# Building VectorE's weighted one-hot with one comparison per 128 edge records, under a new order of work

## What was changed

The four operations for a group of four windows (match of the node, match of the high part, node times weight, outer product) become one operation for each window: an index from 0 to 124 is compared with a key (high part times 5 plus node) and the match multiplied by the weight. Three new operations for each block of up to 16 windows make the key and a weight that is zero where the record is of another window's node. The ranks, the durations that `schedule` assumes for the two steps, and the order of the units are changed too (all values of `RANKS` but "open", and both tuples of ranks): D1 now comes before G4.

```diff
-UNIT_ORDER = "G0 G1 G2 D0 G3 G4 D1 G5 G6 D2 G7 G8 G9 G10"
+UNIT_ORDER = "G0 G1 G2 D0 G3 D1 G4 G5 G6 D2 G7 G8 G9 G10"
...
-                offer(at("load", i), RANKS["records"], ("records", i), 0.55)
+                offer(at("load", i), RANKS["records"], ("records", i), 0.9)
...
-                      RANKS["onehot"], ("onehot", i), 1.0)
+                      RANKS["onehot"], ("onehot", i), 0.65)
...
 def split_records(i):
...
+                dve.wait_ge(s_split, 4 * i + 4)
+                dve.wait_ge(s_parts, i + 1)
+                dve.scalar_tensor_tensor(out=hi_f[:, c], in0=hi_f[:, c], scalar=float(WIN), in1=wn_f[:, c],
+                                         op0=ALU.mult, op1=ALU.add)
+                dve.scalar_tensor_tensor(out=own_w[:, c], in0=wn_f[:, c], scalar=float(WIN - 1),
+                                         in1=wn_f[:, c], op0=ALU.subtract,
+                                         op1=ALU.mult).then_inc(s_off, 1)
+                dve.wait_ge(s_off, i + 1)
+                dve.scalar_tensor_tensor(out=own_w[:, c], in0=own_w[:, c], scalar=0.0,
+                                         in1=records[:, c, 2].bitcast(F32), op0=ALU.is_le,
+                                         op1=ALU.mult).then_inc(s_keys, 1)
 def onehots(k):
...
-                dve.tensor_tensor(node, iota[:, 0:WIN].unsqueeze(1).to_broadcast([P, n, WIN]),
-                                  wn_f[:, c].unsqueeze(2).to_broadcast([P, n, WIN]),
-                                  ALU.is_equal).then_inc(s_node_hit, 1)
-                dve.tensor_tensor(high, iota[:, 0:HI].unsqueeze(1).to_broadcast([P, n, HI]),
-                                  hi_f[:, c].unsqueeze(2).to_broadcast([P, n, HI]), ALU.is_equal)
-                dve.wait_ge(s_node_hit, k + 1)
-                dve.tensor_tensor(node, node, records[:, c, 2].bitcast(F32).unsqueeze(2).to_broadcast(
-                    [P, n, WIN]), ALU.mult).then_inc(s_node_1h, 1)
-                dve.wait_ge(s_node_1h, k + 1)
-                both = [P, n, HI, WIN]
-                dve.tensor_tensor(high_node[:, r, 0:n, :, :], high.unsqueeze(3).to_broadcast(both),
-                                  node.unsqueeze(2).to_broadcast(both), ALU.mult).then_inc(s_onehot, 1)
+                dve.wait_ge(s_keys, block_of(v, g) + 1)
+                for j in range(n):
+                    last = dve.tensor_scalar(high_node[:, r, j, :], iota[:, 0:HI * WIN],
+                                             hi_f[:, at + j:at + j + 1], own_w[:, at + j:at + j + 1],
+                                             ALU.is_equal, ALU.mult)
+                last.then_inc(s_onehot, 1)
```

More of the change, by code:

```diff
@@ L145 @@
 STATS_BEHIND = 3
-UNIT_ORDER = "G0 G1 G2 D0 G3 G4 D1 G5 G6 D2 G7 G8 G9 G10"
[L150 to L156, removed]
+UNIT_ORDER = "G0 G1 G2 D0 G3 D1 G4 G5 G6 D2 G7 G8 G9 G10"
+RANKS = {"open": 5, "near": 0.11, "behind": 0.52, "dve_behind": 0.49, "act_behind": 0.8, "hurry": 11.85,
+         "batch": -1.18, "rawturn": 12.24, "rawlin": -5.77, "merge": -0.05, "windows": 2.3,
+         "built": 1.44, "rowstd": -8.12, "rawxt": 4.98, "rawout": 2.71, "low": 12.69, "select": 10.3,
+         "select_late": 7.03, "place": 3.68, "records": 4.88, "onehot": 2.77, "rowstats": 0.8,
+         "rowshifts": 12.62}
+BUILD_RANKS = (1.59, -3.16, 0.64)
+MULT_RANKS = (13.19, 8.34, 19.31)
 GATHER_US = 1.285
@@ L467, in build @@
         low_1h = sb("low_1h", [P, RING, GROUP, P])
-        high_1h = sb("high_1h", [P, RING, GROUP, HI])
-        node_1h = sb("node_1h", [P, RING, GROUP, WIN])
-        high_node = sb("high_node", [P, RING, GROUP, HI, WIN])
+        own_w = sb("own_w", [P, N_WINDOWS])
+        high_node = sb("high_node", [P, RING, GROUP, HI * WIN])
         dense = sb("dense", [P, HI, max(WINDOWS) * WIN])
@@ L620, in build @@
         s_parts = sem("s_parts")
-        s_node_hit = sem("s_node_hit")
-        s_node_1h = sem("s_node_1h")
+        s_off = sem("s_off")
+        s_gate_x = sem("s_gate_x")
+        s_keys = sem("s_keys")
         s_onehot = sem("s_onehot")
@@ L1171, in build_group @@
                     last = pe.matmul(built_in(k)[:, j * width:(j + 1) * width], low_1h[:, k % RING, j, :],
-                                     high_node[:, k % RING, j, :, :].rearrange("p h n -> p (h n)"),
+                                     high_node[:, k % RING, j, :],
                                      start=True, stop=True)
@@ L1586, in onehots @@
                 n = min(GROUP, WINDOWS[v] - g * GROUP)
-                c = slice(REC0[v] + g * GROUP, REC0[v] + g * GROUP + n)
+                at = REC0[v] + g * GROUP
                 r = k % RING
@@ L1590, in onehots @@
                     dve.wait_ge(s_built, k - RING + 1)
-                dve.wait_ge(s_split, 4 * block_of(v, g) + 4)
-                dve.wait_ge(s_parts, block_of(v, g) + 1)
-                node, high = node_1h[:, r, 0:n, :], high_1h[:, r, 0:n, :]
-                dve.tensor_tensor(node, iota[:, 0:WIN].unsqueeze(1).to_broadcast([P, n, WIN]),
-                                  wn_f[:, c].unsqueeze(2).to_broadcast([P, n, WIN]),
-                                  ALU.is_equal).then_inc(s_node_hit, 1)
-                dve.tensor_tensor(high, iota[:, 0:HI].unsqueeze(1).to_broadcast([P, n, HI]),
-                                  hi_f[:, c].unsqueeze(2).to_broadcast([P, n, HI]), ALU.is_equal)
-                dve.wait_ge(s_node_hit, k + 1)
-                dve.tensor_tensor(node, node, records[:, c, 2].bitcast(F32).unsqueeze(2).to_broadcast(
-                    [P, n, WIN]), ALU.mult).then_inc(s_node_1h, 1)
-                dve.wait_ge(s_node_1h, k + 1)
-                both = [P, n, HI, WIN]
-                dve.tensor_tensor(high_node[:, r, 0:n, :, :], high.unsqueeze(3).to_broadcast(both),
-                                  node.unsqueeze(2).to_broadcast(both), ALU.mult).then_inc(s_onehot, 1)
+                dve.wait_ge(s_keys, block_of(v, g) + 1)
[4 more added lines that the diff above has]
+                last.then_inc(s_onehot, 1)
             def add_bias(q):
```

## The computation

```python
msgs = layernorm(x)[src] * edge_weight[:, None]
agg = segment_sum(msgs, dst, 3125)             # sum over the edges of each node
x = x + agg @ W.T + b
h = layernorm(x)
gates = softmax(h @ gW + gb); topv, topi = top_k(gates, 2)
x = x + shared_mlp(h) + sum_over_top2(softmax(topv) * experts_mlp(h))
```

## The kernel as it stood

| what | before |
|---|---|
| time, median of 3 runs | 417.11 us (415.88 to 417.75) |
| span of the profiled execution | 415.7 us |
| TensorE matmul busy | 364.8 us (88%) |
| VectorE busy | 232.9 us (56%), 959 instructions |
| ScalarE busy | 219.9 us (53%) |
| GpSimd busy | 295.2 us (71%) |
| chain that ended last | GpSimd 61%, issue 20%, TensorE 11%, VectorE 4% |
| last gathered rows land, by the chain | 374.2 us |

### One profiled run, no edit

The page is one execution under the profiler, slowest core; times in us unless marked ns, Lnnn a source line. Parts: engine busy times, 40 slices in busy tenths (PEclk is TensorE's granted clock), DMA queues, the critical chain, the costliest instruction groups (busy, mean ns, idle before and its releaser), DMA issues.

```text
span 415.7 us, 7777 instructions
## 1 busy us (share of the span) xinstructions
PE 364.8 (88%) x2385; PEld 285.9 (69%) x2385; DVE 232.9 (56%) x959; ACT 219.9 (53%) x520; POOL 295.2 (71%) x312
## 2 busy tenths in 40 slices
PE   5997768789998997979999987999999699778984
PEld 4786545668876686768779866778786376565662
DVE  6889779657626648572335654454552365251461
ACT  3676884982423578895313994251433055243370
POOL 7777777777777777777777777777777777777200
PEclk9999889989999999999999999999999799999995
DMA  7998784444444544433343333434343433443200
GB/s 225 359 250 210 229 253 104 105 100 108 117 104 105 128 104 124 125 108 103 103 129 109 104 91 101 133 107 130 101 135 106 128 103 110 131 126 108 70 15 13
DMA packets 51206, 53.14 MB, mean 128 GB/s; under 512 B 29518, under 2 KB 41306, under 8 KB 51162
## 3 DMA queue, kind: packets, MB, share of 16 engines
q0 software_dynamic: 14400, 39.34, 32.5%
q1 hardware_dynamic: 32794, 9.73, 10.1%
q10 hardware_dynamic: 3968, 3.54, 2.6%
HBM read 46.10 MB, written 6.48 MB: 126 GB/s over the span
## 4 chain that ended last, share of the span: by engine, by line
POOL 61%; issue 20%; PE 11%; DVE 4%; DMA 1%; ACT 1%; POOLq 0%; ACTq 0%; DVEq 0%
POOL rows L820 59%; PE hid_ps L1218 2%; POOL rows L804 2%; PE build_ps L1062 1%; PE window_ps L1117 1%; PE tok_ps L1267 1%; DVE row_stats L1492 1%; DVE stats L1356 1%; PE agg_ps L1062 1%; PE agg_ps L1153 1%; DMA gnn_wt_sb<-in_gnn_wt 1%; PE tok_ps L1265 1%; PE hid_ps L1227 1%; DMA rows<-normalised_rows,src_all 1%; PE hid_ps L1049 1%
## 5 line engine op out<-in xcount | busy, mean ns | idle before, releaser
L820 POOL DMA_INDIRECT rows<-normalised_rows,src_all x264 | 257.7, 976 | 80.4 <-issue 80.4
L1182 PE MATMUL agg_ps<-xn_all,dense 128*128 128x256 f32 (+1 forms) x300 | 71.0, 381 | 1.5 <-ACT dense L942 1.5
L1182 PEld LDWEIGHTS agg_ps<-xn_all,dense 128*128 128x128 f32 (+1 forms) x300 | 55.0, 188 | 10.7 <-ACT dense L942 1.6
L1117 PE MATMUL window_ps<-rows,select 128*32 128x256 f32 x600 | 42.9, 413 | 12.0 <-DMA rows<-normalised_rows,src_all 9.5
L977 ACT ACTIVATE h<-hid_ps,b_sb 128x256 f32<-128x256 f32 (+3 forms) x84 | 32.8, 442 | 36.2 <-PE hid_ps L1218 35.0
L895 ACT ACTIVATE low_1h<-iota,lo_f 128x128 f32<-128x128 f32 x153 | 48.5, 394 | 0.7 <-ACT xn_all L881 0.4
L1218 PE MATMUL hid_ps<-xt,ew_sb 128*128 128x256 f32 (+3 forms) x224 | 47.6, 359 | 0.0
L804 POOL DMA_INDIRECT rows<-in_x,src_first x36 | 35.0, 973 | 11.0 <-issue 10.4
L1218 PEld LDWEIGHTS hid_ps<-xt,ew_sb 128*128 128x128 f32 x224 | 38.5, 190 | 5.8 <-issue 1.6
L1117 PEld LDWEIGHTS window_ps<-rows,select 128*32 128x32 f32 x600 | 19.3, 116 | 28.3 <-issue 16.6
L1171 PE MATMUL build_ps<-high_node,low_1h 128*128 128x125 f32 x154 | 22.6, 291 | 7.9 <-issue 3.8
(11 more groups left out here) (171 smaller groups left out, 598.7 us busy)
## 6 DMA issues: line engine op xcount, KB each, us to landing
rows<-normalised_rows,src_all POOLq DMA_INDIRECT x264, 2.8
x_sb<-in_x SPq DMA_DIRECT2D x6, 512.0 KB, 7.4
normalised_rows<-xn_all ACTq DMA_DIRECT2D x6, 512.0 KB
out<-y SPq DMA_DIRECT2D x10, 256.0 KB
records<-in_rec SPq DMA_DIRECT2D x156, 1.5 KB
rows<-in_x,src_first POOLq DMA_INDIRECT x36, 6.1
ew_sb<-in_ew SPq DMA_DIRECT2D x1, 512.0 KB
x_sb<-in_x SPq DMA_DIRECT2D x2, 256.0 KB
```

What stands on the lines that cost most here:

```text
L820: pool.indirect_dma_start(rows[:, b % RING * BATCH + pos, :], None, table[:, :], bass.IndirectOffsetOnAxis(ap=src_all[:, c:c + 1], axis=0) ...
L1117: last = pe.matmul(window_ps[SLOT * g:SLOT * (g + 1), 0:D], select[:, b % RING, j, :], rows[:, b % RING * BATCH + pos, :], start=(i == 0), ...
L1182: last = pe.matmul(dense_ps[0:r, t * D:(t + 1) * D], dense[:, h, t * P:t * P + r], xn_all[:, h, :], start=(h == 0 and t == 0), stop=(h == ...
```

## A guess before measuring

GpSimd's row gathers were taken to bound the kernel until the last gather, with TensorE close behind. 417.1 less 3.5 us of gather holding, with a little lost to TensorE in the tail, gave 414.0 us, range 407 to 421.

## On the chip

The kernel now needs 0.72% less time.

The kernel with the change takes 414.14 us (median of 13 runs, 412.38 to 416.93) against 416.94 us before (13 runs, 413.72 to 417.75). The ratio is 0.9928, with a 95% interval of 0.9904 to 0.9951: by the ratio 3.0 us faster, by the medians 2.8. The profiled execution of after has a span of 410.6 us and is the fastest of its runs; that of before, at 415.7 us, is nearer its median. The 5.1 us between the two spans are therefore more than the change is worth.

What follows compares the result with a forecast made beforehand.

Steps and rivals of the forecast that it cites:

- The main cause: GpSimd's main-path gathers: VectorE's 500-wide product holds them back and its replacement does not; 3.5 us taken as gain.
- the replacement does not hold a gather: Window groups on VectorE: the new comparisons leave gathers unlengthened, unlike the 500-wide product they replace.
- The single gather: A gather begun under two 256-wide VectorE operations with a pair of scalars from a tile; it took its undisturbed 0.95 us.
- the gather under the product: A gather begun while VectorE's 500-wide product ran; it took 1.35 us, ending later by what was left of that product.
- The size of the holding: Gathers meeting the 0.68 us product: about every second held some 0.25 us, 39 times 0.13 is 5 us; 3.5 taken.
- the discount: From 5 us of holding to 3.5, because selectors and bias additions share the gathers' 8 us of lengthening.
- VectorE's saving of 6 to 12 us: VectorE over 39 groups: four 125-wide comparisons in 0.75 to 0.9 us instead of 1.06; small operations take back some 3.
- all that is off the path: VectorE time saved is worth little in itself, as it is busy 24.2 of 50 us in mid-span.
- The new list: Order of units, D1 moved ahead of G4: worth perhaps 2 us either way.
- The other side's way: TensorE takes the new order badly, batches are used later, gathers wait for free rows: 421 us; slower given 0.27.
- The end of the gathers: Gathers end near 367.5 rather than 371 us, and the tail follows if TensorE keeps up.

## Review

### Why the prediction was right, and where not

The prediction gave 414.0 us (407 to 421) and faster; measured were 414.14 us against 416.94, a ratio of 0.9928 (0.9904 to 0.9951). The mechanism held; that the two times agree to 0.1 us is luck, as the terms below show.

**The main cause held.** The prediction said that GpSimd's gathers bound the kernel, that VectorE's old 500-wide product held them back, and that the new operations would take 3.5 us of that away. With the new one-hot operations alone, under the old list, the kernel took 413.8 us, 0.9928 of before (0.9888 to 0.9968): as much as the whole change. Over four profiles with the old one-hot the gathers lost 9.6 us on the mean to lengthening, over three with the new one 6.7 us, and the last gather ended at 388.1 against 385.3 us; without the slowest of the four profiles it is 2.1 us instead of 2.8. That lengthening reaches the end is shown by twins with 78 added VectorE operations of equal time: those with two SBUF inputs cost 3.3 us more than those with one; their gathers lost 4.1 us more, and the last ended 3.7 us later.

**That the replacement does not hold a gather was wrong as stated.** It holds too, but only until the end of an operation with a 0.25 us rhythm. In the trace after, 30 gathers met one, 9 were lengthened, and 1.1 us was lost, of which 0.5 us by one gather that a selector right behind the comparison kept longer; the old product and its 100-wide match lost 3.4 us in the trace before, met by 23 gathers. What counts is the length of the operation that stands in the way, more than whether it holds at all. The single gather from which the prediction read "does not hold" was one that slipped through: in the same trace before, 3 of 7 gathers that met such a 256-wide scaling were lengthened. The prediction also read that the gather under the product ended later by what was left of the product; 0.52 us was left at its start, and it lost 0.40 us, which is what was left 0.13 us after its start.

**The size of the holding came out a little smaller, and no row gave the discount that brought it near.** The prediction worked out 5 us for the product, every second one of 39 meeting the start of a gather, and took 3.5 because others share the 8 us. In the trace before, 13 gathers met the product and 11 were held, for 2.7 us; with the 100-wide match it is 3.4 us. In the trace after, the new comparisons still cost 1.1 us. By the gathers that met a one-hot operation the difference is 1.6 us (3.2 on the mean of four profiles with the old, 1.6 of three with the new); it is 2.4 us if the five gathers that a selector kept on are not laid to the new comparison. The rest of the 2.8 us at the last gather stands with other operations, whose meetings with gathers shift from run to run; the runs do not divide it further.

**VectorE's saving of 6 to 12 us did not exist.** Its busy time rose from 232.9 to 238.3 us. A 125-wide comparison with two scalars from a tile comes every 0.25 us, four of them in 1.0 us, against 1.06 us for the old four operations; the prediction had scaled 0.75 to 0.9 us from a pair of 256-wide ones as if the whole time went with the width. The key and weight operations came on top, 36 of them in twelve blocks where the prediction counted ten. It cost nothing here, as said, because VectorE had room, but "all that is off the path" is not general: with 44 us more of one-input VectorE work (statistics that nothing uses), none of which held a gather, the kernel took 423.13 us, 9 us more than after, and one gather at 71 us waited 7.4 us for a buffer behind TensorE, which waited for one-hots.

**The new list was sized fairly.** The prediction allowed 2 us either way. With the old operations it gives 0.9979 (0.9949 to 1.0008), and added to the new ones it changes nothing that can be measured. The other side's way, gathers that wait for free rows to 421 us, showed only as one wait of 0.9 us with list and operations changed, and as none with the list alone.

**The end of the gathers was misread.** The prediction had them end near 371 us, from the last gather on the chain that ended last. They go on to 387.3 us before and 385.2 us after; the chain of before leaves the gathers there for a landing and then TensorE's work, and the last 13 gathers run beside it. TensorE starts on the last batch 2.1 to 2.7 us after the last gather ends, in the profiles of old and new one-hot alike. The table of before calls 374.2 us the landing of the last rows, and that is the landing of the last rows on the chain only.

**The clock at the end was not in the prediction, and its share is open.** Both profiles of the unchanged kernel ran the last layers at a granted clock of 1.2 GHz and needed 28.4 and 29.3 us behind the last gather; the kernels with the new one-hot needed 25.2 to 25.4 us at 2.4 GHz almost to the end, and so did the new list with the old operations (25.4 us). So that stretch follows the clock and not the one-hot. With six unused matmuls in TensorE's waits of the tail, the old one-hot took 414.69 us and the new one 412.46 us, 2.2 us apart instead of 3.0. So about 2 of the 3 us remain without a low clock in the tail; whether the other 0.8 us come from the clock at the end or from chance, the intervals do not separate, and how many of the runs without a profile end at the low clock no run shows.

### What to carry to other kernels

Where GpSimd's indirect gathers set the time, count what each takes beyond its commonest duration and look which VectorE operation ran at its start: in this kernel long operations with two SBUF inputs were the costly ones, and short ones, statistics, or ones with an input in PSUM, cost little or nothing. VectorE's busy time is no measure of such a change: here it rose and the kernel became faster. And spare time of an engine is local: that VectorE was busy for only 56% of the span did not help in a stretch of 55 us in which it was already busy for 43 to 44 us.

### What the runs showed of the hardware

Cutting one operation into four quarters gave no time back on VectorE: 500 elements with two tensors took 0.68 us; 125 with two scalars took 0.34 us each and started 0.25 us apart. A gather asks for what VectorE holds shortly after its start and, by these traces, at no other time: one that began 0.16 us into a 0.68 us product was lengthened by 0.40 us and ended 0.82 us after the product, as 45 of the 47 held before did after theirs (0.81 to 0.82 us), while 384-wide selectors that began 0.12 to 0.87 us into an unheld gather ran their usual 0.56 us beside it. Of 29 gathers that met one of the added 392-wide statistics of 0.57 us, none was lengthened; of 36 that met an added product of the same length, 32 were.

The granted clock fell to 1.2 GHz in each of the two profiles of the unchanged kernel before its last layers ended, after stretches in which TensorE waited several times for 0.2 to 0.7 us, and the last matmuls took about twice as long (1.71 against 0.86 us). Waits of the same lengths at the same steps stand in the profiles of the change and of the new list alone, whose clock stayed at 1.00, so the waits by themselves do not decide it. The kernel before with small unused matmuls in those waits kept the clock at 1.00 from 390 to 416 us and was faster by 0.4% (ratio 0.9926 to 0.9998).
